# The split of a gather table into three bf16 parts, moved from ScalarE and VectorE into TensorE and PSUM

### What is the reference?

```python
xn = _layernorm(x)
H = xn / max(norm(xn), eps)
msg = (H @ W_gcn)[src] * (dinv[src] * dinv[dst])[:, None]
z_local = segment_sum(msg, dst, n) + b_gcn
z_global = beta / n * (H @ (H.T @ H) @ W_V)
x = x + l2_normalize_rows(relu(z_local + z_global)) + linear_attention(xn)
x = x + shared_and_gated_experts(layernorm(x))
```

### Which lines change?

TensorE now multiplies each tile of x by a diagonal matrix of its factors, in f32, into a bank of PSUM; VectorE builds these diagonals, six units ahead. ScalarE copies the bank out as the first part, TensorE subtracts that part from the bank by a product with a negated bf16 identity, ScalarE copies out the second part, TensorE subtracts this too, and VectorE copies out the third. Six banks of PSUM take turns. TensorE's order in turn u is the product of unit u, the first subtraction of unit u-1 and the second of unit u-3. One semaphore elsewhere is merged into another.

```diff
-NRC = 3
+NDG = 6
+NTB = 6
...
-        rc = cut(NRC * UT * D, NRC, UT, D)
+        dg = cut(NDG * UT * P).rearrange("p (s k n) -> p s k n", s=NDG, k=UT)
...
+        minus = zero_t[:, 0, 0:P // 2].bitcast(BF16)
...
+        TPS = [pb[b][:, :].rearrange("p (k d) -> p k d", k=UT) for b in range(NTB)]
...
+        def remainders(u, part):
+
+            if part == 0:
+                return u + 1 + max(0, u - 2)
+            return u + 1 + min(u + 3, NU)
...
# ScalarE
-            def t_scale(u):
+            def t_first(u):
 
                 slot = u % SLOTS
                 wait(act, t_out[slot], u // SLOTS * 16)
-                for k in range(UT):
-                    n_ = u * UT + k
-                    nc.scalar.activation(tb[:, slot, k, 0:D], xr[:, n_, :], ACT.Copy,
-                                         scale=c_[:, n_:n_ + 1]).then_inc(S["t_ra"], 1)
+                act.wait_ge(S["t_ps"], u + 1)
+                nc.scalar.activation(tb[:, slot, :, 0:D], TPS[u % NTB], ACT.Copy).then_inc(S["t_hi"], 1)
 
             def t_second(u):
-                act.wait_ge(S["t_rc"], (u + 1) * UT)
-                nc.scalar.activation(tb[:, u % SLOTS, :, D:2 * D], rc[:, u % NRC, :, :],
-                                     ACT.Copy).then_inc(S["t_mid"], 1)
+                act.wait_ge(S["t_rem"], remainders(u, 0))
+                nc.scalar.activation(tb[:, u % SLOTS, :, D:2 * D], TPS[u % NTB], ACT.Copy).then_inc(S["t_mid"], 1)
...
-            t_scale(0)
-            t_scale(1)
+            t_first(0)
             for u in range(NU):
-                if u + 2 < NU:
-                    t_scale(u + 2)
+                if u + 1 < NU:
+                    t_first(u + 1)
                 t_second(u)
...
# VectorE
+            V.tensor_scalar(minus, ident[:, :], -1.0, None, ALU.mult).then_inc(S["t_dg"], 1)
...
-            def rest(u):
-                dve.wait_ge(S["t_ra"], (u + 1) * UT)
-                wait(dve, S["t_lo"], u - NRC + 1)
-                for k in range(UT):
-                    n_ = u * UT + k
-                    V.scalar_tensor_tensor(rc[:, u % NRC, k, :], xr[:, n_, :], c_[:, n_:n_ + 1], tb[:, u % SLOTS, k, 0:D],
-                                           ALU.mult, ALU.subtract).then_inc(S["t_rc"], 1)
+            def diagonal(u):
+
+                wait(dve, S["t_ps"], u - NDG + 1)
+                V.tensor_tensor(dg[:, u % NDG, :, :], ident[:, :].unsqueeze(1).to_broadcast([P, UT, P]),
+                                c_[:, u * UT:(u + 1) * UT].unsqueeze(2).to_broadcast([P, UT, P]),
+                                ALU.mult).then_inc(S["t_dg"], 1)
 
             def third(u):
-                dve.wait_ge(S["t_mid"], u + 1)
-                V.tensor_tensor(tb[:, u % SLOTS, :, 2 * D:3 * D], rc[:, u % NRC, :, :], tb[:, u % SLOTS, :, D:2 * D],
-                                ALU.subtract).then_inc(S["t_lo"], 1)
-
-            rest(0)
-            rest(1)
+                dve.wait_ge(S["t_rem"], remainders(u, 1))
+                V.tensor_copy(tb[:, u % SLOTS, :, 2 * D:3 * D], TPS[u % NTB]).then_inc(S["t_lo"], 1)
+
+            for u in range(NDG):
+                diagonal(u)
...
             for u in range(NU):
                 third(u)
-                if u + 2 < NU:
-                    rest(u + 2)
+                if u + NDG < NU:
+                    diagonal(u + NDG)
             dve.wait_ge(S["t_lo"], NU)
...
# TensorE
+            def scaled(u):
+
+                pe.wait_ge(S["t_dg"], u + 2)
+                wait(pe, S["t_lo"], u - NTB + 1)
+                for k in range(UT):
+                    last = T.matmul(TPS[u % NTB][:, k, :], dg[:, u % NDG, k, :], xr[:, u * UT + k, :], start=(k == 0),
+                                    stop=False, skip_group_check=True)
+                last.then_inc(S["t_ps"], 1)
+
+            def less(u, part, ready):
+
+                pe.wait_ge(S[ready], u + 1)
+                T.matmul(TPS[u % NTB], minus, tb[:, u % SLOTS, :, part * D:part * D + D], start=False,
+                         stop=(part == 1), skip_group_check=True).then_inc(S["t_rem"], 1)
+
+            pe.wait_ge(S["t_dg"], 1)
+            for u in range(NU + 3):
+                if u < NU:
+                    scaled(u)
+                if 1 <= u <= NU:
+                    less(u - 1, 0, "t_hi")
+                if u >= 3:
+                    less(u - 3, 1, "t_mid")
+            pe.wait_ge(S["t_lo"], NU)
 
             def start_sums():
```

More of the change, by code:

```diff
@@ L257, in build @@
         cnt_ps, deg_ps = pb[6][:, 0:2 * LB * WH], pb[6][:, 256:256 + NT]
+        TPS = [pb[b][:, :].rearrange("p (k d) -> p k d", k=UT) for b in range(NTB)]
         AGG = [pb[s][:, 0:2 * W].rearrange("p (c w) -> p c w", c=2) for s in range(2)]
         S = {n: sem("s_" + n) for n in (
-            "iota_w deg_c colg const weights dst dst_c lo_c mid_c out_c xpad ast base_f base_b range range_v range_t flag flag_c "
+            "iota_w deg_c colg const weights dst lo_c mid_c out_c xpad ast base_f base_b range range_v range_t flag flag_c "
             "deg_pad deg_part deg_oh deg_ps deg_cp cnt win win_h deg_t cols consts_made wsum wcent "
-            "bn bnm t_ra t_rc t_mid t_lo zclear split zero_l psum0 "
+            "bn bnm t_dg t_ps t_hi t_rem t_mid t_lo zclear split zero_l psum0 "
             "sidx sidx0 gat0 gat1 oh half agg acc "
@@ L1337, in counts_out @@
                     g += n_
-            def t_scale(u):
+            def t_first(u):
                 slot = u % SLOTS
                 wait(act, t_out[slot], u // SLOTS * 16)
-                for k in range(UT):
-                    n_ = u * UT + k
-                    nc.scalar.activation(tb[:, slot, k, 0:D], xr[:, n_, :], ACT.Copy,
-                                         scale=c_[:, n_:n_ + 1]).then_inc(S["t_ra"], 1)
+                act.wait_ge(S["t_ps"], u + 1)
+                nc.scalar.activation(tb[:, slot, :, 0:D], TPS[u % NTB], ACT.Copy).then_inc(S["t_hi"], 1)
             def t_second(u):
-                act.wait_ge(S["t_rc"], (u + 1) * UT)
-                nc.scalar.activation(tb[:, u % SLOTS, :, D:2 * D], rc[:, u % NRC, :, :],
-                                     ACT.Copy).then_inc(S["t_mid"], 1)
+                act.wait_ge(S["t_rem"], remainders(u, 0))
+                nc.scalar.activation(tb[:, u % SLOTS, :, D:2 * D], TPS[u % NTB], ACT.Copy).then_inc(S["t_mid"], 1)
             def low_parts():
                 act.wait_ge(S["dst"], 16)
-                nc.scalar.activation(dst_f, dst_i, ACT.Copy).then_inc(S["dst_c"], 1)
+                nc.scalar.activation(dst_f, dst_i, ACT.Copy).then_inc(S["lo_c"], 1)
                 act.wait_ge(S["deg_pad"], 4)
@@ L1510, in _ @@
                                  ALU.subtract))
-            dve.wait_ge(S["lo_c"], 3)
+            dve.wait_ge(S["lo_c"], 4)
             dve.wait_ge(S["const"], 64)
@@ L1532, in centred @@
                 mid = chain("mid_c")
-                dve.wait_ge(S["dst_c"], 1)
+                dve.wait_ge(S["lo_c"], 1)
                 mid(V.scalar_tensor_tensor(dst_f[:, 0:NG * K].rearrange("p (g k) -> p g k", k=K),
```

### Where does the old version spend its time?

One profiled execution on the slowest core, in us unless ns is written; L12 is line 12 of the kernel. 1 busy time (PEld: TensorE's weight loads), 2 busy tenths in 40 slices (PEclk: granted clock), 3 DMA queues, 4 the chain that ended last, 5 costly groups with the idle time before them and its releaser, 6 DMA issues.

```text
span 2302.2 us, 51644 instructions
## 1 busy us (share of the span) xinstructions
PE 1895.6 (82%) x16790; PEld 1366.6 (59%) x16790; DVE 1386.2 (60%) x4845; ACT 958.6 (42%) x2528; POOL 1648.0 (72%) x1694
## 2 busy tenths in 40 slices
PE   4008988898888988857989898899989999898777
PEld 4005665666566666545666666666666666676555
DVE  9796555565556555434666666656666565666544
ACT  8774444444444444313334343434434343343323
POOL 7747777777777777777777777777777777777760
PEclk9999999999999999978999999999999999999889
DMA  9896666666666666655656666666565665656650
GB/s 329 282 363 200 196 183 179 189 190 192 175 188 188 188 188 169 190 165 157 183 167 173 176 173 174 172 176 176 168 179 172 173 179 170 174 170 175 174 160 15
DMA packets 186394, 425.36 MB, mean 185 GB/s; under 512 B 36323, under 2 KB 102926, under 8 KB 186110
## 3 DMA queue, kind: packets, MB, share of 16 engines
q0 software_dynamic: 107072, 331.26, 50.3%
q1 hardware_dynamic: 79038, 90.56, 11.9%
HBM read 380.41 MB, written 41.28 MB: 183 GB/s over the span
## 4 chain that ended last, share of the span: by engine, by line
POOL 41%; issue 23%; PE 22%; DMA 7%; DVE 4%; ACT 1%; SPq 1%; DVEq 0%; POOLq 0%; ACTq 0%
POOL G L301 41%; PE bank L477 6%; DMA G<-table,sidx 5%; PE bank L320 3%; PE bank L790 2%; DMA table<-G 2%; PE bank L523 1%; PE bank L658 1%; SPq L1092 1%; PE bank L941 1%; PE bank L413 1%; PE bank L530 1%; DMA zT<-in_x 1%; PE bank L651 1%; PE bank L938 1%
## 5 line engine op out<-in xcount | busy, mean ns | idle before, releaser
L301 POOL DMA_INDIRECT G<-table,sidx x1591 | 1544.8, 971 | 546.5 <-issue 520.0
L320 PE MATMUL bank<-oh,G 128*128 128x64 bf16 x9546 | 345.2, 199 | 220.8 <-DMA G<-table,sidx 216.9
L320 PEld LDWEIGHTS bank<-oh,G 128*128 128x128 bf16 x9546 | 325.8, 102 | 267.6 <-DMA G<-table,sidx 134.9
L477 PE MATMUL bank<-wkv,arena 128*128 128x512 f32 x784 | 367.3, 612 | 0.0
L790 PE MATMUL bank<-arena,w 128*128 128x256 f32 x1176 | 284.3, 393 | 0.0
L790 PEld LDWEIGHTS bank<-arena,w 128*128 128x128 f32 x1176 | 226.2, 196 | 56.5 <-issue 25.0
L477 PEld LDWEIGHTS bank<-wkv,arena 128*128 128x128 f32 x784 | 148.7, 201 | 149.4 <-issue 149.4
L799 ACT ACTIVATE arena<-bank,hb 128x256 f32<-128x256 f32 x294 | 123.2, 470 | 269.2 <-PE bank L790 269.2
L503 DVE TENSOR_REDUCE arena<-arena 128x16 f32<-128x1024 f32 x98 | 119.4, 1219 | 164.5 <-ACT arena L488 163.9
L658 PE MATMUL bank<-mp,arena 128*128 128x512 f32 x392 | 186.3, 598 | 0.0
L307 DVE TENSOR_TENSOR oh<-dloc,iota_w 128x448 bf16<-128x448 bf16 x228 | 141.1, 619 | 6.3 <-issue 6.3
(11 more groups left out here) (261 smaller groups left out, 2974.6 us busy)
## 6 DMA issues: line engine op xcount, KB each, us to landing
G<-table,sidx POOLq DMA_INDIRECT x1591
arena<-in_x SPq DMA_DIRECT2D x194, 128.0 KB, 2.8
table<-G SPq DMA_DIRECT2D x49, 384.0 KB, 5.4
out_rows<-arena SPq DMA_DIRECT2D x97, 128.0 KB
zT<-in_x SPq DMA_DIRECT2D x13, 896.0 KB, 14.5
arena<-stash SPq DMA_DIRECT2D x10, 896.0 KB
stash<-w POOLq DMA_DIRECT2D x23, 384.0 KB, 6.3
arena<-srow SPq DMA_DIRECT2D x10, 448.0 KB, 4.7
```

The lines of the kernel that those rows point to most:

```text
L301: pool.indirect_dma_start(G[:, s * K + j, :], None, table, bass.IndirectOffsetOnAxis(ap=sidx[:, n:n + 1], axis=0)).then_inc(S[f"gat{s}"], 16)
L320: last = nc.tensor.matmul(AGG[s][:, c, :], G[:, s * K + j, o_:o_ + P], oh[:, s, j, :], start=(j == 0 and part == 0 and c == 0), stop=(j == ...
L477: last = nc.tensor.matmul(pb[bank][:, :], ttk[:, s, c, :], wkv[:, c, half * INNER:(half + 1) * INNER], start=(c == 0), stop=(c == 1))
```

### How long did it take before?

| Quantity | Before |
|---|---|
| Median time of three runs | 2305.3 us |
| Time of the profiled execution | 2303.98 us |
| Span of the profiled execution | 2302.2 us |
| PE busy | 1895.6 us (82%) |
| POOL busy | 1648.0 us (72%) |
| DVE busy | 1386.2 us (60%) |
| ACT busy | 958.6 us (42%) |
| Factors c complete | 78.8 us |
| First table write issued | 85.8 us |
| Last table write issued | 164.5 us |

### What did the forecast say?

The table stage was taken as bound by DMA from 90 to 150 us, then by VectorE to 160, its end carrying to the kernel's end; +2 - 1 + 2 = +3 us gave 2308 us, range 2300 to 2322.

### Did it help?

About level: a run takes 0.5% more time than it did.

The changed kernel took 2314.56 us, the median of 18 runs from 2307.5 to 2321.49; the kernel before, run beside it, 2303.57 us (18 runs from 2295.99 to 2313.34). The ratio is 1.005, with a 95% interval of [1.0037, 1.0063]: 11 us slower. The profiled execution took 2319.46 us.

What follows compares the result with a forecast made beforehand.

Steps and rivals of the forecast that it cites:

- the stage's end carries over to the end of the kernel: Table stage to first indirect gather, a microsecond later: a shift of the stage's end reaches the kernel's end nearly whole.
- the DMA engines bound the stage for most of its length: Table stage, 90 to 150 us: writes share engines with stash traffic, DMA share 1.03 at 371 GB/s; no faster split helps.
- TensorE's time per unit: Table stage: 0.95 + 2 x 0.28 = 1.5 us a unit on TensorE, no better than VectorE's 1.3.
- the forecast 2 us lost in the last units: Last ten units of the table stage: TensorE at 1.5 us a unit against VectorE's 1.3 adds 2 us.
- a shorter reuse of slots: Table stage: slots reused sooner, with two ScalarE calls instead of three, give back about 1 us.
- The start: Start of the table stage: half-speed TensorE makes writes start 3 to 5 us later; half is lost, +2 us.
- The strongest way to a slower end: Whole table stage: TensorE, interrupted by slot waits, stays at half speed, 3 us a unit, 147 us instead of 82, near 2370.
- the last of the sum: Whole kernel: the table stage's +3 us gives 2308 us, no change by the bound; chance of within 0.2% 0.46.
- the sum, +3: Table stage: +2 us in the last units, -1 from slot reuse, +2 at the start, giving +3 us.

Runs made afterwards that it cites:

- the five padded ones: Changed kernel with 12 executed, 135 executed or 135 untaken instructions added: 1.0006, 1.0037, 1.0011; kernel before with 121 executed or untaken: 1.0044, 1.0038 of the kernel before.

### Why the time came out so

**The main cause is not in the stage that was changed.** The change adds 633 instructions to TensorE's list, and this moves the head of a later loop, over the pairs of tiles, to 8 instructions before the end of a fetched piece of 256. At each of its three jumps back TensorE runs these few, then waits again, 2.4 to 2.6 us, for the next piece, and behind that runs for 3.4 to 10.2 us at the lower clock level. The kernel before with only 121 instructions in a branch that is not taken, which put its loops at the same places, went from 2300.8 to 2307.6 us, ratio 1.0038 [1.0022, 1.0055]; the changed kernel with its loops put back where they had been, by 135 instructions in such a branch, went to 1.0011 [1.0002, 1.0021] of the kernel before. The change as it stands is at 1.005 [1.0037, 1.0063], 11 us.

**That the stage's end carries over to the end of the kernel** held. Where 135 executed waits put the first gather from the table off from 168.6 to 174.9 us, the rest of the kernel took as long as before (2133.0 us for 2133.6), and the profiled execution took 5.8 us more (2309.81 for 2303.98), the median 9.2.

**That the DMA engines bound the stage for most of its length, so that no faster split helps,** held: their share was 0.99 at 355 GB/s from 90 to 100 us (1.03 at 371 before), and the first gather from the table came at 168.6 us in both kernels.

**TensorE's time per unit** was forecast at 1.5 us, 0.95 for two f32 products and 0.28 for each subtraction. In the timeline units follow each other by 1.29 to 1.30 us, which is just what VectorE needed before (1.3 us from its instructions between 150 and 160 us). In the chain the two products take 0.86 us, which leaves 0.43 for the two subtractions; the estimate had taken the first from a mean over the main stage and the second from short products of 64 columns. So the forecast 2 us lost in the last units were not lost. The 1 us that a shorter reuse of slots was to give back shows nowhere by itself: ScalarE waited 20.8 us for slots, 13.0 before.

**The start** was forecast 3 to 5 us later, from TensorE at half speed for four units. It was 1.2 us later: the first write left 8.2 us after the factors, 7.0 before. TensorE was at half speed only for its first eight records (3.75 us, against 0.86 for each four later) and the next group; from 85 us on it ran at full speed. The granted clock stands at 1.00 in that stretch, and why these first records were slow no run here shows.

**The strongest way to a slower end, half speed through the whole stage,** did not come. After a wait of 5.7 us for a slot at 105 us the granted clock fell to 0.74 for the stretch from 110 to 120 us, and then stood at 1.00 until 160.

**The step that failed** is the last of the sum: that the 3 us of the stage (2 lost at its start, 2 in its last units, 1 given back by the slots) are the change of the whole kernel, "no change by the bound". Code that the diff does not touch stood in it at nothing, without a reason, and by its new place in the instruction list it cost some 9 us (1.005 as built, 1.0011 with the loops put back). That 2314.56 us still lies in the forecast range, 2300 to 2322, is luck: most of the 11 us have a cause for which the prediction has no term.

**The rest, 1.0011 of the kernel before or about 3 us,** has the size of the sum, +3, but not by its terms, since those of start and tail were both too large; this too is luck. In that run's profiled execution, with the loops put back, what was lost lay ahead of the first gather from the table, which came 3.7 us later than before: 2.1 us in the factors, on which the table stage waits (they were complete at 77.7 to 80.9 us in the seven profiled executions), and 1.6 in the stage (91.4 us for 89.8; in the kernel as changed it took 89.2). From there on it was 1.5 us shorter than before, in spite of 18.7 us more at the lower clock. One execution does not settle what the 0.11% are, and the interval begins at 1.0002.

### What carries over to other kernels?

A change that adds or removes instructions ahead of a loop moves that loop's head against the fetched pieces: before a difference of half a per cent is put down to the change, look at the first instructions after each jump back for a second gap that waits for nothing. The test is cheap: instructions in a branch that is never taken, ahead of the loop, move it and are not executed. Two versions of a kernel are best compared with their loops at the same places, and padding that is executed must be kept off the critical path.

### What did the runs show of the hardware?

- A jump back of this loop (3,388 instructions a turn) cost TensorE 0.7 to 1.9 us even in a good place (before, 1.92, 0.96 and 0.72 us at the three jumps); the piece at the loop's head was fetched anew each time. At the first jump the next piece's fetch began 3.6 to 3.8 us after it in the two kernels compared, 2.0 to 3.4 us in the five padded ones. A head with 8 instructions left paid a second gap of 1.8 to 2.6 us at all nine jumps, and one with 129 left paid none at nine. The Trainium skill, "Runtime: NRT & Kernel Launch", section "Instruction fetch mechanics", says that blocks of 16 KiB, 256 instructions, are fetched in sequence and that a taken branch to a block outside the held window stalls until the target is fetched. The trace agrees on the size of the pieces (16,384 bytes) and on the first gap; that a second gap follows where the target lies near the end of its block is this case's finding.
- In the changed kernel the gaps explain 12.0 - 3.6 = 8.4 us of idle time, and the half speed behind them adds to it: the four records of 512 columns that took 1.72 us at full clock took 3.42 after the jump at 1445 us.
- The three jumps did not all cost the same with the loops at the same places: in the kernel before, its loops moved by a branch not taken, the second jump (1647 us) had gaps of only 0.82 and 1.80 us, the clock stayed at 1.00 behind it, and the four records of 512 columns took 1.72 us; behind the first and third jump they took 3.26 and 2.94 us.
- The 135 instructions of waits for a semaphore that is already set, when executed, put the table's first write off by 8 us (16.1 us after the factors for 8.2).
